# Order of the woven steps in a four-layer convolution kernel: first level in halves, levels over more steps

### What is the reference?

```python
    x = x + _L0_conv_ref(_gn(x), L0_conv_weight, L0_conv_bias)     # 3x3 convolution, 32 to 32 channels
    x = x + _L1_conv_ref(_gn(x), L1_conv_coeff_real, L1_conv_coeff_imag, L1_conv_proj)   # 32x32 low Fourier modes, mixed over channels
    x = x + _L2_conv_ref(_gn(x))     # 17x17 box filter, mean, per channel
    x = x + _L3_conv_ref(_gn(x))     # three-level wavelet pyramid
```

```python
        for level in range(levels):
            sh, sw = (H // 2 ** level, W // 2 ** level)
            temp = result[:, :, :sh, :sw].reshape(B * C, 1, sh, sw)
            approx = jax.lax.conv_general_dilated(temp, K, window_strides=(1, 1), padding='SAME', dimension_numbers=('NCHW', 'OIHW', 'NCHW'))
            down = approx[:, :, ::2, ::2][:, :, :sh // 2, :sw // 2]
            result = result.at[:, :, :sh // 2, :sw // 2].set(down.reshape(B, C, sh // 2, sw // 2))
```

### Which lines change?

TensorE's first level (`rows1`) is cut into two halves of two channels each, at lags 3 and 4 in place of one piece at lag 2; the second level goes from lag 4 to 6 and the third from 5 to 7. ScalarE's copies of the levels go from lags 3, 5, 6 to 5, 7, 8, and `left` is cut in two halves at lags 4 and 6. In ScalarE's loop the order `high`, `sums_high`, `square`, `left` becomes `left`, `square`, `sums_high`, `high`. In VectorE's loop the pyramid's pieces stand ahead of `spec_add`, not behind it, and `odd_rows` goes from lag 4 to 6; `pyramid_add` keeps lag 11. The functions `odd` and `before` and the lists `uws` and `L2s` are placeholders: `odd(m)` is 0, `before(m)` is m, and each list has one buffer, the one of before.

```diff
@@ -552,16 +558,19 @@
                                       skip_group_check=True)
                 last.then_inc(S["box2_done"], 1)
 
-            def rows1(m):
-                pe.wait_ge(S["uw_ready"], m + 1)
-                if m:
-                    pe.wait_ge(S["l1_ready"], m)
+            def rows1(m, half):
+                if half == 0:
+                    pe.wait_ge(S["uw_ready"], m + 1)
+                    if m:
+                        pe.wait_ge(S["l1_ready"], before(m))
                 for r in range(2):
-                    last = mm(ps[:, 6, :].rearrange("p (c n) -> p c n", c=4), d1v[:, r, :], uw[:, :, r, :], start=r == 0, stop=r == 1)
-                last.then_inc(S["rows1_done"], 1)
-
-            def low(src, dv, at, half):
-                o = ps[:, 7, at:at + 4 * half].rearrange("p (c n) -> p c n", c=4)
+                    last = mm(ps[:, (6, 0)[odd(m)], 256 * half:256 * half + 256].rearrange("p (c n) -> p c n", c=2), d1v[:, r, :],
+                              uws[odd(m)][:, 2 * half:2 * half + 2, r, :], start=r == 0, stop=r == 1)
+                if half:
+                    last.then_inc(S["rows1_done"], 1)
+
+            def low(src, dv, bank, at, half):
+                o = ps[:, bank, at:at + 4 * half].rearrange("p (c n) -> p c n", c=4)
                 mm(o, dv[:, 0, :], src[:, :, 0:2 * half:2], start=True, stop=False)
                 mm(o, dv[:, 1, :], src[:, :, 1:2 * half:2], start=False, stop=False)
                 return mm(o[:, :, 1:half], dv[:, 1, :], src[:, :, 1:2 * half - 2:2], start=False, stop=True)
@@ -587,10 +596,11 @@
             cols(0)
             cols(1)
             for n in range(STEPS + 1):
-                m = group_at(n, 2)
-                if m is not None:
-                    rows1(m)
-                m = group_at(n, 4)
+                for half in range(2):
+                    m = group_at(n, 3 + half)
+                    if m is not None:
+                        rows1(m, half)
+                m = group_at(n, 6)
                 if m is not None:
                     low2(m)
                 if n < C * B:
@@ -604,7 +614,7 @@
                     cols((n + 3) // 2)
                 if 3 <= n < C * B + 3:
                     box2(n - 3)
-                m = group_at(n, 5)
+                m = group_at(n, 7)
                 if m is not None:
                     low3(m)
                 k = image_of_stats(n, 6)
@@ -758,39 +768,40 @@
             def third_out(m):
                 act.wait_ge(S["low3_done"], m + 1)
                 act.wait_ge(S["l2_placed"], m + 1)
-                src = ps[:, 7, 256:384].rearrange("p (c n) -> p c n", c=4)
+                src = ps[:, (7, 1)[odd(m)], 256:384].rearrange("p (c n) -> p c n", c=4)
                 act.activation(L1[m % 3][0:16, :, 0:32], src[0:16], ACT.Copy)
                 act.activation(R[m % 3][0:16, :, 0:32], src[32:48], ACT.Copy).then_inc(S["l3_placed"], 1)
 
-            def left(m):
-                k, g = m // 8, m % 8
+            def left(m, half):
+                k, gi = m // 8, 2 * (m % 8) + half
+                act.wait_ge(S["norm_ready"], k + 1)
                 act.wait_ge(S["uw_ready"], m + 1)
-                for gi in range(2 * g, 2 * g + 2):
-                    xo = X[1 - k % 2][:, 2 * gi:2 * gi + 2, :, 0:128].rearrange("p c r w -> p (c r) w")
-                    last = act.activation(xo, xo, ident, bias=norms[k % 2][:, 5, gi:gi + 1], scale=norms[k % 2][:, 4, gi:gi + 1])
-                last.then_inc(S["left_added"], 1)
+                xo = X[1 - k % 2][:, 2 * gi:2 * gi + 2, :, 0:128].rearrange("p c r w -> p (c r) w")
+                act.activation(xo, xo, ident, bias=norms[k % 2][:, 5, gi:gi + 1], scale=norms[k % 2][:, 4, gi:gi + 1]
+                               ).then_inc(S["left_added"], 1)
 
             columns_out(0)
             for n in range(STEPS + 1):
                 if n % 2 == 0 and n // 2 + 1 < G * B:
                     columns_out(n // 2 + 1)
-                for lag, stage in ((3, first_out), (5, second_out), (6, third_out)):
+                for lag, stage in ((5, first_out), (7, second_out), (8, third_out)):
                     m = group_at(n, lag)
                     if m is not None:
                         stage(m)
+                for half in range(2):
+                    m = group_at(n, 4 + 2 * half)
+                    if m is not None:
+                        left(m, half)
+                if 5 <= n < C * B + 5:
+                    square(n - 5)
+                if 2 <= n < C * B + 2:
+                    sums_high(n - 2)
                 if n < C * B:
                     high(n)
-                if 2 <= n < C * B + 2:
-                    sums_high(n - 2)
-                if 5 <= n < C * B + 5:
-                    square(n - 5)
                 k = image_of_stats(n, 8)
                 if k is not None:
                     act.wait_ge(S["summed"], k + 1)
                     act.activation(st[:, 2, 0:G], st[:, 5, 0:G], ACT.Sqrt).then_inc(S["std_ready"], 1)
-                m = group_at(n, 4)
-                if m is not None:
-                    left(m)
 
         @block.gpsimd
         def _(pool):
@@ -1220,17 +1231,17 @@
                         stage(k)
                 if 4 <= n < C * B + 4:
                     box_add(n - 4)
+                for lag, stage in ((0, columns_start), (1, columns_end), (2, right), (6, odd_rows), (11, pyramid_add)):
+                    m = group_at(n, lag)
+                    if m is not None:
+                        stage(m)
                 if n < C * B:
                     spec_add(n)
+                if 2 <= n < C * B + 2:
+                    sums_low(n - 2)
                 k = image_of_stats(n, 5)
                 if k is not None:
                     stats_reduce(k)
-                for lag, stage in ((4, odd_rows), (0, columns_start), (1, columns_end), (2, right), (11, pyramid_add)):
-                    m = group_at(n, lag)
-                    if m is not None:
-                        stage(m)
-                if 2 <= n < C * B + 2:
-                    sums_low(n - 2)
 
 
 def kernel(x, L0_conv_weight, L0_conv_bias, L1_conv_coeff_real, L1_conv_coeff_imag, L1_conv_proj):
```

More of the change, by code:

```diff
@@ L208, in build @@
         thi, tlo = f16parts(conv_mem, 2048), f16parts(conv_mem, 3072)
-        uw = work[:, 5120:6144].rearrange("p (c r n) -> p c r n", c=4, r=2)
+        uws = [work[:, 5120:6144].rearrange("p (c r n) -> p c r n", c=4, r=2)]
         L1 = [work[:, 6144 + 512 * e:6656 + 512 * e].rearrange("p (c n) -> p c n", c=4) for e in range(3)]
-        L2 = conv_mem[:, 4096:4352].rearrange("p (c n) -> p c n", c=4)
+        L2s = [conv_mem[:, 4096:4352].rearrange("p (c n) -> p c n", c=4)]
         R = [work[0:64, 7680 + 512 * e:8192 + 512 * e].rearrange("p (c n) -> p c n", c=4) for e in range(3)]
@@ L252, in x1_count, with odd, before @@
             return (0, 64, 48, 80)[k]
+        def odd(m):
+            return 0
+        def before(m):
+            return m
         STEPS = 41 + 4 * 8 * B + 11
@@ L330, in _ @@
                 sp.wait_ge(S["right_added"], m + 1)
-                sp.wait_ge(S["left_added"], m + 1)
+                sp.wait_ge(S["left_added"], 2 * m + 2)
                 if g and k + 2 < B:
@@ L571, in low2 @@
                 if m:
-                    pe.wait_ge(S["l3_placed"], m)
-                low(L1[m % 3], d2v, 0, 64).then_inc(S["low2_done"], 1)
+                    pe.wait_ge(S["l3_placed"], before(m))
+                low(L1[m % 3], d2v, (7, 1)[odd(m)], 0, 64).then_inc(S["low2_done"], 1)
             def low3(m):
@@ L577, in low3 @@
                 pe.wait_ge(S["l2_placed"], m + 1)
-                low(L2, d3v, 256, 32).then_inc(S["low3_done"], 1)
+                low(L2s[odd(m)], d3v, (7, 1)[odd(m)], 256, 32).then_inc(S["low3_done"], 1)
             def sums(k):
@@ L743, in first_out @@
                 for q in range(2):
-                    last = act.activation(L1[m % 3][:, 2 * q:2 * q + 2, :].rearrange("p c n -> p (c n)"), ps[:, 6, 256 * q:256 * q + 256], ident,
+                    last = act.activation(L1[m % 3][:, 2 * q:2 * q + 2, :].rearrange("p c n -> p (c n)"), ps[:, (6, 0)[odd(m)], 256 * q:256 * q + 256], ident,
                                           bias=norms[k % 2][:, 1, 2 * g + q:2 * g + q + 1], scale=norms[k % 2][:, 0, 2 * g + q:2 * g + q + 1])
@@ L750, in second_out @@
                 if m:
-                    act.wait_ge(S["low3_done"], m)
-                src = ps[:, 7, 0:256].rearrange("p (c n) -> p c n", c=4)
-                act.activation(L2, src, ACT.Copy).then_inc(S["l2_ready"], 1)
+                    act.wait_ge(S["low3_done"], before(m))
+                src = ps[:, (7, 1)[odd(m)], 0:256].rearrange("p (c n) -> p c n", c=4)
+                act.activation(L2s[odd(m)], src, ACT.Copy).then_inc(S["l2_ready"], 1)
                 act.activation(L1[m % 3][0:32, :, 0:64], src[0:32], ACT.Copy)
@@ L1174, in channels4 @@
```

(9 more changed lines are left out.)

### What does the profiler show before the change?

The page is one execution under the profiler, slowest core; times in us unless marked ns, Lnnn a source line. Parts: engine busy times, 40 slices in busy tenths (PEclk is TensorE's granted clock), DMA queues, the critical chain, the costliest instruction groups (busy, mean ns, idle before and its releaser), DMA issues. The chain is left out here.

```text
span 1223.9 us, 28330 instructions
## 1 busy us (share of the span) xinstructions
PE 1064.5 (87%) x11476; PEld 931.4 (76%) x11476; DVE 911.7 (74%) x2189; ACT 619.4 (51%) x1263; POOL 344.4 (28%) x213
## 2 busy tenths in 40 slices
PE   0699989998999899999896888799998999899665
PEld 0699989998999899999784666577776777677433
DVE  7388838886787768865685666778887888888875
ACT  5323352334432442124463656567776777677654
POOL 0344014411343034411122333333332333333000
PEclk9999989999999999999997999999998999899998
DMA  9563177506861566100006000002443444441234
GB/s 393 199 252 133 54 306 268 215 20 275 317 231 40 235 261 254 73 1 1 1 13 263 1 1 1 1 1 77 131 133 110 138 138 138 133 143 70 104 155 189
DMA packets 27452, 167.41 MB, mean 137 GB/s; under 512 B 3168, under 2 KB 3296, under 8 KB 11872
## 3 DMA queue, kind: packets, MB, share of 16 engines
q1 hardware_dynamic: 23904, 141.04, 31.5%
q10 hardware_dynamic: 3456, 25.17, 5.0%
HBM read 107.47 MB, written 58.72 MB: 136 GB/s over the span
## 5 line engine op out<-in xcount | busy, mean ns | idle before, releaser
L379 PE MATMUL ps<-Whi,conv_mem 128*128 128x128 f16 x2048 | 346.1, 220 | 8.0 <-POOL conv_mem L803 8.0
L380 PE MATMUL ps<-Wlo,conv_mem 128*128 128x128 f16 x2048 | 346.1, 220 | 0.0
L381 PE MATMUL ps<-Whi,conv_mem 128*128 128x128 f16 x2048 | 346.0, 220 | 0.0
L823 POOL TENSOR_TENSOR conv_mem<-x,conv_mem 128x512 f16<-128x512 f32 x128 | 173.6, 1356 | 333.1 <-ACT conv_mem L720 333.0
L379 PEld LDWEIGHTS ps<-Whi,conv_mem 128*128 128x128 f16 x2048 | 201.5, 98 | 8.6 <-POOL conv_mem L803 5.7
L380 PEld LDWEIGHTS ps<-Wlo,conv_mem 128*128 128x128 f16 x2048 | 201.5, 98 | 0.0
L381 PEld LDWEIGHTS ps<-Whi,conv_mem 128*128 128x128 f16 x2048 | 201.6, 98 | 0.0
L720 ACT ACTIVATE conv_mem<-x 128x512 f16<-128x512 f32 x128 | 80.3, 627 | 156.3 <-DVE x L1126 154.0
L803 POOL TENSOR_TENSOR conv_mem<-conv_mem 128x1161 f16<-128x1161 f32 x32 | 74.2, 2321 | 253.7 <-ACT conv_mem L633 253.7
L1130 DVE TENSOR_TENSOR conv_mem<-ps,conv_mem 128x512 f16<-128x512 f32 x128 | 88.2, 689 | 72.5 <-ACT conv_mem L727 72.5
L525 PE MATMUL ps<-cst,work 128*128 128x256 f32 x512 | 139.7, 397 | 0.0
(11 more groups left out here) (210 smaller groups left out, 1857.9 us busy)
## 6 DMA issues: line engine op xcount, KB each, us to landing
x<-x_pairs SPq DMA_DIRECT2D x32, 1024.0 KB, 6.3
out<-x SPq DMA_DIRECT2D x32, 1024.0 KB, 4.1
x_dram<-x ACTq DMA_DIRECT2D x24, 1024.0 KB, 6.9
x<-x_dram SPq DMA_DIRECT2D x24, 1024.0 KB, 6.4
conv_mem<-x_blocks SPq DMA_DIRECT2D x32, 580.5 KB, 3.7
work<-x_blocks SPq DMA_DIRECT2D x32, 580.5 KB, 3.8
x<-coeff SPq DMA_DIRECT2D x8, 1024.0 KB, 5.9
cst<-const SPq DMA_DIRECT2D x1, 1290.0 KB, 21.9
```

The costliest lines, as they stand in the source:

```text
L379: mm(o, xh, Whi[:, d, :], start=d == 0, stop=False)
L380: mm(o, xh, Wlo[:, d, :], start=False, stop=False)
L381: last = mm(o, xl, Whi[:, d, :], start=False, stop=d == 3)
L823: gp.tensor_tensor(xlo[n % 4].rearrange("p r w -> p (r w)"), X[1 - n // C % 2][:, n % C, :, :].rearrange("p r w -> p (r w)"), xhi[n % 4].r ...
```

### What were the times without the change?

| | us |
|---|---|
| median of 3 runs | 1223.85 |
| lowest, highest | 1221.51, 1224.15 |
| the profiled execution's own time | 1225.73 |
| its span in the trace | 1223.9 |

### What was expected?

It took a loop from ScalarE's order to bound the early steps, TensorE's work next, and VectorE's waits to cost time with the pyramid. Sum: 1223.85 - 16 - 16 - 5 + 1 = about 1188 us, 1158 to 1218 in 8 of 10.

### Did it help?

The edit saved 4.1% of the run time.

The changed kernel takes 1172.99 us (median of 4 runs, 1171.78 to 1173.8) against 1223.95 us for the kernel before on the same chip: ratio 0.9587, 95% interval 0.9571 to 0.9604, 51 us less. The trace has a span of 1172.0 us. A few runs took over 1.5% more than the fastest of the same kernel, at a lower granted clock, and every ratio leaves them out, while the medians count all runs.

What follows compares the result with a forecast made beforehand.

Steps and rivals of the forecast that it cites:

- The loop before the pyramid: Steps before the first pyramid group: ScalarE's order makes 3.20 us a step; turned round, about 2.8, giving back about 16 us.
- the new order puts VectorE's pyramid piece into the first wait: Pyramid steps: the piece fills VectorE's wait for the spectrum's product, 26.1 us in 290; part of the 16 us counted.
- takes the cause of the second away: Pyramid steps: the new order ends VectorE's wait for ScalarE's high part, 19.3 us in 290; part of the 16 us.
- The evening out of TensorE's steps: Pyramid steps: first level in halves and level two two steps later even out TensorE's steps; no size of its own.
- The bound of "0.29 us times some 90 steps, 26 us": Pyramid steps: about 3.75 us a step against 3.46 of TensorE, so at most 26 us to gain; 16 counted.
- The forecast for the steps with pyramid away from the statistics: Pyramid steps: filling VectorE's first wait, removing the second's cause and evening out TensorE give 16 us of the 26 us bound.
- some 5 us were expected with the tail together: Four image boundaries, first level no longer right behind the statistics; tail half, first level fills a wait: some 5 us together.
- The cost of the doubled first-level matmuls: TensorE's first level: twice as many matmuls stream as many columns and cost about 1 us.
- The strongest way to the other side: Pyramid steps: later spectrum's addition closes a new loop, 0.4 us a step over 90 steps, near 1229 us; slower 0.12.

### Why the prediction held, and where its steps failed

The forecast was 1188 us, 1158 to 1218, and faster; measured were 1172.99 us, in the range, 15 us below the middle. That the number came so near is in part luck: the steps before the pyramid gave 10 us more than forecast, the pyramid's steps away from the statistics 10 us less.

The main cause of the outcome is three parts, which sum to 45.7 of the 51 us. ScalarE's exchange (the sums' high part ahead of the image's) gives 26.4 us in the 40 steps without pyramid: 124.4 to 97.9 us with that exchange alone, and nothing in the pyramid's steps. The later lags, the first level in halves, the new places of ScalarE's left part and squares, and the odd rows and statistics later on VectorE give 44.6 us in the pyramid's steps (353.3 to 308.6 us, from the kernel before with ScalarE's exchange to the changed kernel with VectorE's pieces put back behind the spectrum's addition). VectorE's new order, the pyramid's pieces ahead of the spectrum's addition, takes 25.3 us of that back (308.6 to 334.0 us). Of the rest 2.4 us lie in the tail and some 3 us ahead of the changed code.

- The loop before the pyramid. The forecast said that the spectrum's addition, ScalarE's two copies, the low part and the box addition form a loop of 3.20 us, and that exchanging the two copies cuts it. With the exchange alone the loop was gone. The size was off: 16 us expected at 2.8 us a step, 26.4 measured at 2.45 (97.9 us in 40 steps). Nothing came between that loop and TensorE's own work; the expected rest of 0.3 us a step was a guess.
- The step that failed is "the new order puts VectorE's pyramid piece into the first wait", which is VectorE's wait for the spectrum's product, 26.1 us in 290. The wait is filled, but with a longer instruction. Before, VectorE's first piece of each group (1.22 us) never started during GpSimd's subtraction of the image's low part. Ahead of the spectrum's addition it does in 22 of 32 groups and takes up to 1.79 us, and with the other pieces the loss is some 2.0 us for each four steps. With the pieces put back behind the addition the kernel took 1151.2 us, 21.8 us less than the changed one; with the pieces left in front and only a quarter of the subtraction they took 1.22 us again and the kernel 1142.43 us. In both, 8 steps fell from 29.84 to 27.36 us, TensorE's own work. The trace of the kernel before has a sign of such meetings: GpSimd's subtraction has a mean of 1356 ns, while single ones take 1.16 us and others 1.98.
- VectorE's second wait is the one for ScalarE's high part of the sums, and that the new order "takes the cause of the second away" failed too for the pyramid's steps. The exchange alone took this wait from 19.3 to 5.2 us (860 to 1150 us) and still left 8 pyramid steps at 31.17 us (before 31.06), since they were bound there by a second loop of almost the same length: ScalarE's left part (1.41 us) ahead of the second level's copies, TensorE waiting for them at the third level, and the first level of 1.72 us right behind. The chain of waits of the kernel before already had this stretch in it, every 15.54 us:

```profile
1015.45 1.41 ACT x L770 x2
...
1017.84 0.38 ACT work L756
...
1018.36 0.47 PE ps L565 x2
...
1019.28 1.72 PE ps L560 x4
...
1030.99 1.41 ACT x L770 x2
```

  (L770 is the left part, L756 one of the copies, L565 the third level, L560 the first.) An end of one wait is worth only the distance to the next loop.
- The evening out of TensorE's steps was named, but not priced by itself. The later lags, the halves and what goes with them, the 44.6 us above, are the largest term: with the two new orders on ScalarE and VectorE but without these the kernel took 1233.86 us, more than before. Moving the left part alone one step later took it off the chain of waits and made the kernel no faster than before (1224.91 us), since the first level then waited for VectorE, one step behind the piece that feeds it. Lags of 3 and 4 in place of 2 leave no such wait. Both halves in one step, with VectorE's old order, took 1165.24 us against 1151.2, and most of that lies where VectorE's pieces then met the subtraction: in 16 steps without such meetings it was 54.87 against 54.72 us. The Trainium skill, "Perfetto Trace Analysis", section "Optimizing Scalar/DVE Operations", says that where ScalarE or VectorE isn't saturated but causes gaps on other engines, breaking up its instructions may let work be completed sooner. The change does this to TensorE's own piece, and no run here shows a gain from that cut apart from the meetings of VectorE and GpSimd.
- The bound of "0.29 us times some 90 steps, 26 us" was too low, and the kernel with the pieces put back passed it. The forecast counted 16 steps in 60 us, 3.75 us a step; by the additions of the spectrum it was 31.06 us for 8, 3.88 a step. TensorE's own work is 3.42 us a step (27.36 for 8), so the distance was 0.46 us.
- The forecast for the steps with pyramid away from the statistics, some 16 us, was mis-sized: the seven stretches of 8 steps without them gave 6.0 us in all, 1.22 us in each of four. At the three stretches of 8 steps with them the gain was 4.7, 3.9 and 3.9 us, 12.5 in all, where some 5 us were expected with the tail together. There the kernel before has TensorE waiting for VectorE's statistics and for the piece behind them, and then runs at the lower clock, as its busy time by stretch shows (PEclk is the granted clock as a part of 2.4 GHz, the last column but two):

```profile
914.00:923.00 9.00, 5.35 (x46) 4.27 (x45) 8.73 (x23) 6.47 (x16) 3.49 (x3) 0.93 0.75 233
923.00:929.00 6.00, 5.84 (x13) 3.14 (x14) 1.68 (x5) 0.26 (x1) 0.07 (x1) 0.53 0.00 0
```

  TensorE is busy 5.35 of 9 us, and in the 6 us that follow it is granted 0.53, near the lower level of 1.2 GHz. In these 6 us stand the first level, 3.78 us (at the full clock it took 1.99 behind a like wait, in the kernel with the left part one step later), and the product of the spectrum, 1.72 where it takes 0.88. In the changed kernel the clock is low at this place too (0.57 from 1006 to 1010 us), but the first level is no longer there; the second is, and it loses less (2.48 us in the chain of waits, where the kernel before with ScalarE's exchange has it at 1.62).
- The cost of the doubled first-level matmuls, about 1 us, was a term without a row. In the chains of waits at the full clock the two halves take 0.92 us each, 1.84 for the 1.72 of one piece; over 32 groups that is an estimate of 4 us.
- The strongest way to the other side, a new loop from the later spectrum's addition, was real, and ScalarE's order is what holds it off: with the image's high part first again the changed kernel took 1266.62 us, and VectorE stood 17.5 of 60 us waiting for the sums' high part. The forecast had this rival at 1229 us and tied it to the pieces' place alone; its own term, 0.4 us times 90 steps on top of 1188, gives 1224.

What stays open: how the 44.6 us divide between the lags, the halves and the other parts, since single steps of them move the meetings of VectorE and GpSimd as well.

### What carries over to other kernels?

When engines run fixed lists and meet every step, look for an instruction that stands ahead of another without being needed by it, and ask for each engine which wait would be next; a loop cut next to one of equal length brings nothing (here 31.06 and 31.17 us for 8 steps), and the same cut elsewhere brings all of it. Before a piece is moved into an engine's idle time, read in the timeline what VectorE and GpSimd do at that moment: in these traces whichever started first kept its time, so the engine with time to spare should be the one that comes second. Measure the parts of a bundled change in both directions, since one of them may be paying for another: here one part cost 25 us of a change that gained 51.

### What did the runs show of the hardware?

An addition of 8 columns on VectorE, 0.15 to 0.17 us by itself, took 1.12 to 1.15 us where it started 0.03 to 0.31 us behind GpSimd's subtraction (1.16 to 1.41 us long), and ended 0.02 to 0.03 us after it: the cost of such a meeting is about the rest of the other's instruction, not a share of one's own. A copy of 64x512 that took 0.42 us took 1.27 in the same way, and a piece of 1.22 us took 1.79 when 0.70 us of the subtraction were left. Instructions of VectorE with one input in PSUM, such as the box addition, kept their time, 0.74 to 0.75 us for 128x512, also when they started during a subtraction.

The spread between runs differs from kernel to kernel. The kernel before with ScalarE's exchange and the left part one step later has TensorE waiting 1.38 us in the pyramid's groups, and took 1208 to 1235 us in ten runs, with granted clocks of 0.977 to 0.944 over the span. The changed kernel with VectorE's pieces put back, whose chain of waits away from the statistics is TensorE's alone, stayed within 1151.0 to 1152.3 us in four. But the changed kernel with the image's high part first, where TensorE waits more than in either (idle for 60 us between 760 and 1100 us, against 41 and 23), stayed within 1266.0 to 1268.4 us in four, so waits alone don't explain the spread, and its cause stays open.
